# First attention of a gated cross-attention stack: probabilities divided before they are turned, heads produced turned

### What is the reference?

```python
def _L0_xattn_ref(q, kv, Wq, Wk, Wv, Wo, bo):     # q: layer-normed x, 128 x 128; kv: 77 x 64
    ...
    qh = (q @ Wq).reshape(B, N, NUM_HEADS, HEAD_DIM).transpose(0, 2, 1, 3)
    kh = (kv @ Wk).reshape(B, M, NUM_HEADS, HEAD_DIM).transpose(0, 2, 1, 3)
    vh = (kv @ Wv).reshape(B, M, NUM_HEADS, HEAD_DIM).transpose(0, 2, 1, 3)
    scores = jnp.einsum('bhnd,bhmd->bhnm', qh, kh) * scale
    attn = jax.nn.softmax(scores, axis=-1)
    out = jnp.einsum('bhnm,bhmd->bhnd', attn, vh)
    out = out.transpose(0, 2, 1, 3).reshape(B, N, INNER)
    return out @ Wo + bo
```

### What was edited?

The exponents of the first attention stay in PSUM, in place of the scores; ScalarE also accumulates their sums, into a new tile. VectorE takes the reciprocal of the sums and writes exponents times reciprocal into SBUF, and these probabilities are turned. The weighing now has a head's 64 columns of values as weights and the turned probabilities (128 tokens) as the moving side, so that it leaves the heads turned, the two heads of a pair in the lower and upper 64 partitions. The transpose of the heads and ScalarE's copy of them go; VectorE copies the turned heads, and also the queries. The scores have three banks in turn. The column of ones of the first attention's values goes. The plan of the first attention is new; the DMA queues are as they were.

```diff
 FIRST_PLAN = {
-    "project_keys": (6300, 7156),
-    "project_values": (9614, 11509),
-    "project": (8400, 10228, 11081, 12000, 13091, 13538, 14672, 15935),
-    "scores": (11295, 12621, 13305, 14458, 14928, 16149, 17380, 18611),
-    "transpose_probs": (12835, 14244, 15186, 16363, 17594, 18825, 19776, 21073),
-    "weigh_values": (13816, 15400, 16631, 17862, 19093, 20324, 21556, 22787),
-    "transpose_heads": (15828, 17273, 18290, 19521, 20966, 22154, 23215, 24018),
-    "output": (17059, 18397, 20752, 21287, 22261, 23322, 24125, 24713),
...
+    "project_keys": (7400, 8256),
+    "project_values": (9200, 12397),
+    "project": (10400, 10814, 11927, 12183, 13929, 14357, 15052, 15654),
+    "scores": (11457, 11671, 12837, 14143, 14838, 15868, 16872, 17890),
+    "transpose_probs": (13715, 14624, 16082, 17142, 18108, 19055, 19987, 20895),
+    "weigh_values": (15308, 16338, 17356, 18360, 19296, 20232, 21169, 22105),
+    "output": (16658, 17676, 18680, 19616, 20552, 21489, 22425, 23041),
+    "exponent": (12383, 13037, 14474, 15406, 16060, 17025, 17958, 18905),
+    "copy_probs": (14195, 15128, 16714, 17679, 18626, 19559, 20467, 21376),
+    "copy_queries": (11134, 11348, 12514, 13590, 14489, 14944, 16252, 17401),
+    "minimum": (12033, 12289, 13826, 14719, 15681, 16675, 17599, 18466),
+    "invert_totals": (13152, 14051, 15243, 16175, 16900, 18167, 19171, 19674),
+    "scale_probs": (13365, 14264, 15456, 16450, 17175, 18691, 19384, 20107),
+    "copy_turned": (15947, 16977, 17969, 18973, 19909, 20845, 21782, 22718),
...
-        values_a = sb("values_a", [CTX, H, HD + 1])
+        values_a = sb("values_a", [CTX, H, HD])
+        totals = sb("totals", [P, 2, GH])
...
-            return {"project": QK + g % 2, "project_values": PT + g, "scores": S + g % 2, "transpose_probs": (PT, QK + 1)[g % 2 if blk else 0],
+            return {"project": QK + g % 2, "project_values": PT + g, "scores": (S, S + 1, T)[g % 3] if blk == 0 else S + g % 2, "transpose_probs": (PT, QK + 1)[g % 2 if blk else 0],
...
# TensorE, mask (ahead of the scores) and transpose_probs
-                if n >= 2:
+                if blk == 0:
+                    if g >= 3:
+                        pe.wait_ge(o_sb, g - 2)
+                elif n >= 2:
                     pe.wait_ge(p_sb, GH * (n - 1))
...
+                if blk == 0:
+                    pe.wait_ge(o_sb, n + 1)
                 for h in range(GH):
-                    pe.wait_ge(p_sb, GH * n + h + 1)
+                    if blk > 0:
+                        pe.wait_ge(p_sb, GH * n + h + 1)
...
+            def weigh_first(g):
+
+                pe.wait_ge(pt_sb, g + 1)
+                if g == 0:
+                    pe.wait_ge(va_sb, 2)
+                if g >= 1:
+                    pe.wait_ge(ht_sb, g)
+                for h in range(GH):
+                    mm = pe.matmul(ps[HD * h:HD * h + HD, bank(0, "weigh_values", g), 0:P], values_a[:, GH * g + h, :],
+                                   probs_t[0:CTX, g % 2, h, :], start=True, stop=True)
+                mm.then_inc(pv_ps, 1)
...
# ScalarE, exponent
+                    if blk == 0:
+                        act.activation(found, found, ACT.Exp, bias=row_min[:, n % 2, h:h + 1],
+                                       scale=-1.0, accum_out=totals[:, n % 2, h:h + 1]).then_inc(p_sb, 1)
+                        continue
...
# VectorE
+            def copy_queries(blk, g):
+                dve.wait_ge(t_ps, g + 1)
+                if g >= 2:
+                    dve.wait_ge(s_ps, g - 1)
+                dve.tensor_scalar(queries_t[:, g % 2, :], ps[:, QK + g % 2, 0:P], -HD ** -0.5, None, ALU.mult).then_inc(t_sb, 1)
+
+            def invert_totals(blk, g):
+                dve.wait_ge(p_sb, GH * (g + 1))
+                if g >= 2:
+                    dve.wait_ge(o_sb, g - 1)
+                dve.reciprocal(rsum[:, g % 2], totals[:, g % 2]).then_inc(rs_sb, 1)
+
+            def scale_probs(blk, g):
+
+                dve.wait_ge(rs_sb, g + 1)
+                if g >= 2:
+                    dve.wait_ge(pt_ps, g - 1)
+                found = ps[:, bank(0, "scores", g), 0:GH * CTX].rearrange("p (h k) -> p h k", h=GH)
+                dve.tensor_tensor(probs[:, g % 2, :, 0:CTX], found, rsum[:, g % 2].unsqueeze(2).to_broadcast([P, GH, CTX]),
+                                  ALU.mult).then_inc(o_sb, 1)
+
+            def copy_turned(blk, g):
+                dve.wait_ge(pv_ps, g + 1)
+                if g >= 2:
+                    dve.wait_ge(y_ps, g - 1)
+                dve.tensor_copy(heads_t[:, g % 2, :], ps[:, bank(0, "weigh_values", g), 0:P]).then_inc(ht_sb, 1)
```

More of the change, by code:

```diff
@@ L117 @@
     "turn_tokens": (4750,),
-    "project_keys": (6300, 7156),
-    "project_values": (9614, 11509),
-    "project": (8400, 10228, 11081, 12000, 13091, 13538, 14672, 15935),
-    "mask": (11294, 12620, 13304, 14457, 14927, 16148, 17379, 18610),
-    "scores": (11295, 12621, 13305, 14458, 14928, 16149, 17380, 18611),
-    "transpose_probs": (12835, 14244, 15186, 16363, 17594, 18825, 19776, 21073),
-    "weigh_values": (13816, 15400, 16631, 17862, 19093, 20324, 21556, 22787),
-    "transpose_heads": (15828, 17273, 18290, 19521, 20966, 22154, 23215, 24018),
@@ L126 @@
-    "output": (17059, 18397, 20752, 21287, 22261, 23322, 24125, 24713),
[L127 to L139, removed]
+    "project_keys": (7400, 8256),
+    "project_values": (9200, 12397),
+    "project": (10400, 10814, 11927, 12183, 13929, 14357, 15052, 15654),
+    "mask": (11456, 11670, 12836, 14142, 14837, 15867, 16871, 17889),
+    "scores": (11457, 11671, 12837, 14143, 14838, 15868, 16872, 17890),
@@ new lines @@
+    "transpose_probs": (13715, 14624, 16082, 17142, 18108, 19055, 19987, 20895),
+    "weigh_values": (15308, 16338, 17356, 18360, 19296, 20232, 21169, 22105),
+    "output": (16658, 17676, 18680, 19616, 20552, 21489, 22425, 23041),
+    "copy_input": (9719,),
+    "copy_keys": (8533, 9389),
+    "copy_values": (10573, 13691),
+    "exponent": (12383, 13037, 14474, 15406, 16060, 17025, 17958, 18905),
+    "copy_probs": (14195, 15128, 16714, 17679, 18626, 19559, 20467, 21376),
+    "gates": (20745,),
@@ L140 @@
+    "copy_odd_keys": (8533, 9389),
+    "copy_queries": (11134, 11348, 12514, 13590, 14489, 14944, 16252, 17401),
[3 more added lines that the diff above has]
+    "copy_turned": (15947, 16977, 17969, 18973, 19909, 20845, 21782, 22718),
+    "bias": (21980,),
 }
@@ L601, in transpose_probs @@
                     pe.wait_ge(va_sb, 1)
+                if blk == 0:
+                    pe.wait_ge(o_sb, n + 1)
                 for h in range(GH):
-                    pe.wait_ge(p_sb, GH * n + h + 1)
+                    if blk > 0:
+                        pe.wait_ge(p_sb, GH * n + h + 1)
                     tr = pe.transpose(ps[0:keys, bank(blk, "transpose_probs", g), h * P:h * P + P], probs[:, n % 2, h, 0:keys], ident)
                 tr.then_inc(pt_ps, 1)
+            def weigh_first(g):
[8 more added lines that the diff above has]
+                mm.then_inc(pv_ps, 1)
             def weigh_values(blk, g):
+                if blk == 0:
+                    weigh_first(g)
+                    return
                 n, keys = G * blk + g, KEYS[blk]
@@ L610, in weigh_values @@
                 pe.wait_ge(pt_sb, n + 1)
-                if 0 < blk < LAST:
+                if blk < LAST:
                     bank_read(blk, "weigh_values", g)
-                elif blk == LAST:
+                    if blk == 1 and g == 0:
+                        pe.wait_ge(ones_sb, 2)
+                    pe.wait_ge(v_sb, VB * (blk - 1) + GH * g // VH + 1)
+                else:
                     if g >= 2:
                         pe.wait_ge(o_sb, n - 1)
[L616 to L625, removed]
+                    if g == 0:
+                        pe.wait_ge(vc_sb, 1)
+                source = values_c if blk == LAST else values
                 for h in range(GH):
@@ L635, in transpose_heads @@
                 pe.wait_ge(o_sb, n + 1)
-                if 0 < blk < LAST:
+                if blk < LAST:
                     bank_read(blk, "transpose_heads", g)
-                elif blk == 0 and n > 0:
-                    pe.wait_ge(ht_sb, n)
                 pe.transpose(heads_at(blk, g), heads_c[:] if blk == LAST else heads_out[:, n % 2, :], ident)\
@@ L726, in feed_forward @@
                     landed(pe, "w2_rest")
-                    pe.wait_ge(ones_sb, 4)
                 hidden_rows = [(hid[:, k, :], w2_full[:, l, k * P:k * P + P]) for k in range(FC - 1)]
@@ L845, in copy_values @@
                     act.wait_ge(va_ps, b + 1)
-                    act.activation(values_a[:, VH * b:VH * b + VH, 0:HD],
+                    act.activation(values_a[:, VH * b:VH * b + VH, :],
                                    ps[0:CTX, PT + b, :].rearrange("p (h d) -> p h d", h=VH), ACT.Copy).then_inc(va_sb, 1)
@@ L862, in copy_qk @@
                     act.wait_ge(s_ps, n - 1)
```

(16 more changed lines are left out.)

### What did one profiled run look like?

The page is one execution under the profiler, slowest core; times in us unless marked ns, Lnnn a source line. Parts: engine busy times, 40 slices in busy tenths (PEclk is TensorE's granted clock), DMA queues, the critical chain, the costliest instruction groups (busy, mean ns, idle before and its releaser), DMA issues.

```text
span 242.5 us, 5320 instructions; the slowest of 8 cores (240.6 to 242.5 us)
## 1 busy us (share of the span) xinstructions
PE 232.3 (96%) x1522; PEld 184.6 (76%) x1522; DVE 151.7 (63%) x518; ACT 160.1 (66%) x543; POOL 95.4 (39%) x118
## 2 busy tenths in 40 slices
PE   8699989999999999999999999999999998999996
PEld 2488556888569885898668995798758984959995
DVE  5145379754997459953797549964599543535342
ACT  2187359964999559975799659995699763832210
POOL 4036059600897019900596008930299000000000
DMA  6999999999306000430007000060000000000000
GB/s 116 224 292 298 323 339 324 333 335 325 145 25 252 3 1 1 129 133 3 3 0 259 3 0 3 25 237 3 0 4 0 3 0 3 1 1 3 0 3 11
DMA packets 5999, 25.25 MB, mean 104 GB/s; under 512 B 828, under 2 KB 2172, under 8 KB 5330
## 3 DMA queue, kind: packets, MB, share of 16 engines
q1 hardware_dynamic: 5458, 24.29, 30.7%
q10 hardware_dynamic: 512, 0.61, 1.4%
HBM read 24.83 MB, written 0.07 MB: 103 GB/s over the span
## 4 chain that ended last, share of the span: by engine, by line
PE 55%; issue 22%; DVE 9%; POOL 8%; DMA 4%; ACT 1%; ACTq 0%; DVEq 0%; POOLq 0%
PE ps L587 8%; PE ps L627 7%; PE ps L761 6%; POOL rnorm L986 4%; DMA wqo_a<-in_wqo_a 4%; PE ps L604 4%; PE ps L556 4%; PE ps L530 4%; PE ps L661 4%; PE ps L771 3%; PE ps L479 3%; POOL rot_cos L979 2%; DVE rot_sin L1098 2%; PE ps L640 2%; PE ps L724 2%
## 5 line engine op out<-in xcount | busy, mean ns | idle before, releaser
L986 POOL TENSOR_TENSOR rnorm<-sumsq,minus_half 128x4 f32<-128x4 f32 x48 | 51.1, 1067 | 32.6 <-DVE sumsq L1105 32.4
L882 ACT ACTIVATE probs<-ps,row_min 128x128 f32<-128x128 f32 (+1 forms) x128 | 37.8, 362 | 1.6 <-DVE row_min L1133 1.3
L1133 DVE TENSOR_REDUCE row_min<-ps 128x2 f32<-128x256 f32 (+1 forms) x64 | 25.0, 392 | 17.0 <-PE ps L587 15.4
L971 POOL TENSOR_TENSOR rstd<-moments,minus_half 128x1 f32<-128x1 f32 x10 | 5.6, 556 | 76.1 <-DVE moments L1175 48.9
L587 PE MATMUL ps<-keys_t,queries_t 128*128 128x256 f32 x96 | 31.0, 404 | 0.0
L979 POOL TENSOR_TENSOR rot_cos<-rot_cos,rot_sin 128x256 f32<-128x256 f32 x42 | 30.3, 728 | 0.0
L530 PE MATMUL ps<-wqkv,x_shift_t 128*128 128x256 f32 x96 | 27.2, 386 | 0.2 <-DVE half_gate L1072 0.2
L872 ACT ACTIVATE keys_t<-ps 64x128 f32<-64x128 f32 x96 | 25.8, 269 | 0.6
L890 ACT ACTIVATE probs_t<-ps 128x256 f32<-128x256 f32 (+1 forms) x64 | 23.3, 383 | 3.8 <-PE ps L604 2.5
L627 PE MATMUL ps<-values,probs_t 128*128 128x65 f32 x192 | 25.8, 267 | 0.0
L627 PEld LDWEIGHTS ps<-values,probs_t 128*128 128x128 f32 x192 | 25.2, 191 | 0.7
(11 more groups left out here) (169 smaller groups left out, 451.4 us busy)
## 6 DMA issues: line engine op xcount, KB each, us to landing
wqkv<-in_wqkv SPq DMA_DIRECT2D x5, 1536.0 KB, 26.2
wqkv<-in_experts SPq DMA_DIRECT2D x8, 768.0 KB, 6.3
wo_w<-in_wo_w SPq DMA_DIRECT2D x6, 853.0 KB, 18.7
wqkv<-in_wqkv SPq DMA_DIRECT2D x2, 512.0 KB, 12.1
w_full<-in_w_full SPq DMA_DIRECT2D x6, 128.0 KB, 25.7
row<-in_row SPq DMA_DIRECT2D x1, 578.0 KB, 12.0
wkv_a<-in_wkv_a SPq DMA_DIRECT2D x2, 256.0 KB, 5.4
wqo_a<-in_wqo_a ACTq DMA_DIRECT2D x2, 256.0 KB, 10.6
```

The lines of the kernel that those rows point to most:

```text
L882: act.activation(probs[:, n % 2, h, 0:keys], found, ACT.Exp, bias=row_min[:, n % 2, h:h + 1], scale=-1.0).then_inc(p_sb, 1)
L986: pool.tensor_tensor(rnorm[:, m % 2], sumsq[:, m % 2], minus_half[:], ALU.pow).then_inc(rn_sb, 1)
L1133: dve.tensor_reduce(row_min[:, n % 2], found, AX.X, ALU.min).then_inc(mn_sb, 1)
```

### What were the times without the change?

| | us |
|---|---|
| median of 3 runs | 245.55 (245.29 to 246.57) |
| the profiled execution's own time | 244.42 |
| its span, slowest core | 242.5 (cores: 240.6 to 242.5) |
| TensorE busy, share of the span | 232.3 (96%) |
| VectorE busy | 151.7 (63%) |
| ScalarE busy | 160.1 (66%) |
| GpSimd busy | 95.4 (39%) |
| granted TensorE clock, all cores | 0.999 to 1.0 |

### What happened to the run time?

The kernel now needs 1.0% less time.

| | before | after |
|---|---|---|
| median of 4 runs, us | 245.59 (245.29 to 246.57) | 242.15 (241.85 to 242.32) |
| ratio, 95% interval | | 0.9896 (0.9848 to 0.9945) |
| profiled execution's own time, us | 244.42 | 242.18 |
| span of the slowest core, us | 242.5 | 240.1 |
| spans of the 8 cores, us | 240.6 to 242.5 | 239.2 to 240.1 |

The kernel became 3.4 us faster by its medians, 2.6 us by the ratio (1.4 to 3.7), 2.2 to 2.4 us by the two profiled executions.

The account below looks back on a forecast made before the run. TensorE was taken to set the first attention's pace. First weighing 0.2 us later, seven periods gaining 1.0 us, the tail 1.0, and a little for shorter weighings: 2.0 us faster, 243.5 us, between 241.7 and 245.4.

Parts of the forecast that it names:

- what stands ahead of the first weighing: First attention: reciprocal and scaling (0.46 us) now precede the first weighing, which comes about 0.2 us later.
- the third bank: Third PSUM bank for the first attention's scores: hides part of the 0.46 us of reciprocal and scaling; no size given.
- The sum: First weighing about 0.2 us later, seven periods gain 1.0, tail gains 1.0: 1.8 us, with shorter weighings 2.0 us.
- TensorE sets the pace: First attention: TensorE takes 1.36 us per pair of heads; removing one transpose saves 0.12 us in each pair's chain.
- Seven periods of 1.22 us: First to last weighing in the first attention: seven periods of about 1.22 instead of 1.36 us, 1.0 us gained.
- The weighing itself: TensorE's weighing of two heads in the first attention: left at 0.39 to 0.43 us, though 64 weight columns may be cheaper.
- The end behind the last weighing: Last weighing to last output of the first attention: 0.95 instead of 1.97 us, 1.0 us gained.
- VectorE as the limit: First attention: VectorE's five operations, forecast 1.36 us; needing 1.6 or more per pair gives about 246.5 us; slower: chance 0.08.
- The layers behind: Behind the first attention: the first local layer starts earlier by as much as is gained there.

### Why was the prediction right, and where it was wrong?

The forecast was 243.5 us (241.7 to 245.4), faster by 2.0 us. Measured were 242.15 us against 245.59: the direction and the range held. The forecast laid the whole gain on the new form of the attention, and in the runs the form made the smaller part of it. That the number came so near is in part luck.

**The main cause.** Two things made the kernel faster, and the forecast counted one. Beside each other on one chip the kernel before took 245.94 us, the kernel before with only the first projection of the values moved into TensorE's wait for the queries' weights 243.76 us, the changed kernel with that projection put back 244.78 us, and the changed kernel 242.88 us. So the move is worth 1.9 to 2.2 us in the medians, and the new form 0.9 to 1.2 us; with the projection put back its ratio to the kernel before is 0.9966 (0.9931 to 1.0002), not clear of no change. In the stage, from the first query projection to the gated residual (commonest value over the cores 16.54 us before, 14.50 us after), the move gave 0.7 us in the old kernel and 1.0 us in the changed one, and the form 1.0 to 1.3 us. The move counts for more in the medians because it also spares the cores a fall of TensorE's clock, told below.

This was one chip. On another, where in every execution of the two mixed kernels some core's clock fell, mostly late in the program, the kernel before with only the move took 246.16 us and the changed kernel with the projection put back 246.94 us, against 245.77 us; the changed kernel itself was not timed there.

**The step that failed: what stands ahead of the first weighing.** The prediction had the first weighing come 0.2 us later, for reciprocal and scaling, with the third bank hiding part of them. With the new form alone (values' projection put back) it came 6.0 us behind the first query projection instead of 4.7, 1.3 us later. Neither reciprocal nor scaling ends a wait there. The new plan runs further ahead: the scores of two pairs more, and the query projection and the turning of probabilities of one pair more, stand before the first weighing, 0.96 us of TensorE's work, and the first scores wait 0.37 us for VectorE's copy of the queries. With the values' projection moved out ahead of the stage, the first weighing came at 5.1 us. The new plan in the diff shows this order of work, and the trace of before showed the 2.05 us of idle TensorE that the moved projection fills. The sum took none of it up.

**TensorE sets the pace: right.** Eight transposes added to the changed kernel lengthened its stage by 0.98 us, 0.12 us each, the price the prediction gave them.

**Seven periods of 1.22 us: right in the sum, not in its reason.** They took 8.05 us, 1.15 us each, 1.49 us less than before. Up to 0.96 us of that is the work that now stands ahead of the first weighing and only changed its place. The prediction wanted 0.12 us less in every pair. A full pair takes 1.27 us, against 1.34 and 1.27 us in the kernel before: the transpose is gone, but the output matmul behind the new weighing takes 0.42 us instead of 0.22. The late pairs take 1.01 us, the last 1.22 us, instead of 1.16, 1.46 and 1.46 us; one weighing there had waited for the reciprocal and the division of the pair before, 0.48 us of VectorE in the chain. The weighing itself, taken at 0.39 to 0.43 us, had taken up to 0.63 us in this stretch, and takes 0.37 us now.

**The end behind the last weighing: right in kind, too hopeful.** 1.22 us instead of 1.97; 0.95 was forecast. The weighing (0.37 us), an output matmul of 0.42 us and one warming set (0.43 us) fill it.

**VectorE as the limit: did not come.** Its five operations came to the forecast 1.36 us a pair, and it waited for TensorE. The danger lay beside it: the scores' bank is now held until the scaling, and with two banks instead of three the stage was 18.08 us, 1.5 us longer than that of the kernel before, with TensorE's scores waiting six times for VectorE's scaling. The prediction named the third bank and gave it no number.

**The layers behind: not quite as before.** The prediction had the first local layer start earlier by as much as the stage gains, and no term for the layers themselves. The six layers took 0.3 us more, nearly all in the fourth, in each profile of the new form that was compared; why stays open.

**The clock: not thought of.** The prediction took one trace at full clock for the kernel. In a further profile of the kernel before, cores 2 and 4 waited 2.2 and 1.9 us for the queries' weights, then got a mean clock of 0.74 and 0.57 between 12 and 16 us, and their stage took 18.2 and 18.1 us instead of 16.5. Since the slowest core is the time, this is the likely source of the 1.0 to 1.2 us by which the medians differ more than the traces at full clock; on the chip with all four kernels it was 245.94 against 242.88 us over all executions, and 244.06 against 242.88 where no core fell below 0.997, which for the kernel before are 4 of 27 executions. For the first four runs of the kernel before no clocks but those of the profiled one are known, so there it is inferred.

### What carries over to other kernels?

Read a new order of work together with the waits of the old trace: a piece of independent work moved into a wait for weights (0.86 us here) gave 0.7 to 1.0 us of the stage, 0.3 to 0.4 us in the medians of executions at full clock (probably less because not every core waits), and it spared cores a fall of the clock that cost up to 1.7 us. Count also what a new order moves ahead of the stretch that you measure, or a gain is taken for a saving that is only a change of place. When a result stays in PSUM for one more step, count how long its bank is held and how many banks that needs, before counting the operations saved. And where the time is that of the slowest of eight cores, a trace of one execution at full clock is not the median: list the granted clock of all cores in many executions of both kernels.

### What did the runs show of the hardware?

A wait of TensorE for a DMA of 1.9 to 2.2 us was followed on two cores by the clock's lower level: between 12 and 16 us means of 0.74 and 0.57 were granted, mixtures of 2.4 and 1.2 GHz. It is not certain to happen: in the first profile of the kernel before a core waited 2.05 us and kept 1.00. The Trainium skill, "TensorE: Matmul & The Clock Gate", Part 1, says that the array runs at 1.2 GHz by default and when idle, and that activity releases it to 2.4 GHz. The trace agrees in the two levels, and in that a wait stood before each fall. But the clock was granted at 1.00 through the wait itself. On core 2 it was at 0.50 from 11 us, just after the matmuls came back at 10.70 us, and at 1.00 again from 14.5 us; on core 4 the matmuls came back at 11.27 us, and the clock was at 0.50 only from 13 to 16 us.

Late in the program, in the experts, cores were granted about 0.8 in some executions (0.83 on average between 220 and 243 us), and an expert took 3.20 instead of 2.68 us. The Trainium skill, "TensorE: Matmul & The Clock Gate", Part 1 (Seeing it yourself), tells of a peak-current limiter that takes a whole die to 13/16 of the clock once three of its cores run dense matmuls. The level agrees: with the values' projection put back, a core was granted 0.81 between 224 and 243 us. That it takes the whole die does not: in that execution cores 4 and 5 had a mean clock of 0.98, and 6 and 7, of the same die, had 1.0. Whether the changed kernel meets this fall on the chip where its variants did was not tried.

Three smaller things. Two matmuls of 64 weight columns into the lower and upper half of the partitions took 0.37 us together, a little less than the 0.39 to 0.50 us of two with 128 weight columns and 65 moving ones, where TensorE had not waited just before. A matmul right behind them, with 128 weight columns, took 0.42 us instead of 0.22. And ScalarE's sum beside an exponent shows as an instruction of 0.20 us of its own, but it does not cost that much: exponents of one pair start about 0.3 us apart (12.68 and 12.99 us), and about 0.22 us apart in the kernel before (two of 0.32 us each take 0.54 us together).
